# A four-layer graph network on eight cores: another static interleaving of the strands in each engine's program

## The chip, the cores and the metric

The kernel runs on all 8 cores of one Trainium2 chip. Every core runs the same program on its own 4 of 32 graphs; there is no traffic between cores. The metric is the device time of the slowest core in microseconds (us). Matmuls run on TensorE (PE), elementwise work on VectorE (DVE), ScalarE (ACT) and GpSimd (POOL); SyncE (SP) issues the DMAs.

## The reference, cut to what matters

Four graph layers follow one another, each with a residual and a layer norm. x is 32 x 256 x 256 (graphs, nodes, features), adj 256 x 256.

```
x = layernorm(x + (adj @ x) @ W0 + b0)                  # L0
h = x                                                   # L1: three gated steps
for _ in range(3):
    av = concat(adj @ h, adj @ h)
    z  = sigmoid(av @ w3.T + b3 + h @ u3.T + bu3)
    r  = sigmoid(av @ w4.T + b4 + h @ u3.T + bu3)
    hv = tanh(av @ w5.T + b5 + (r * h) @ u5.T + bu5)
    h  = (1 - z) * h + z * hv
x = layernorm(x + h)
x = layernorm(x + attention(x, mask=-1e9*(1-adj) added, Wq, Wk, Wv, Wo))        # L2: 8 heads of 32
x = layernorm(x + o + layernorm(o) * gamma + beta)               # L3: o = attention(x, mask=adj != 0)
```

## The kernel before

A core's 4 graphs are cut into two threads of 2 graphs (512 rows) each, called 0 and 1 here and in the table of orders. Thread 0 has its own SBUF buffers and four PSUM banks, thread 1 has its own too, so that one thread's matmuls can run while the other waits for DVE or ACT. Products in f16 are split into a high and a low part (`_hi`, `_lo`), and the low part of a matrix is made by DVE from the high part that ACT has rounded.

Each engine's program is written out without loops or branches. `whole` (from line 1003 on) walks over a string of the table `ORDER` (line 89), one string for each engine. A piece such as `0*18` means: the next 18 slots of strand 0. The strands are

- `w`: weight preparation. On ACT, slot k rounds matrix k of the list adjT, w0, u3, w4, w3, w5, u5, q2, k2, v2, o2, q3, k3, v3, o3 to `W_hi`. On DVE, slots 1 to 3 and 5 to 16 make the matching `W_lo` (line 1070), slot 4 adds bias vectors, and slot 17 (lines 1074 to 1079) builds the two attention masks `neg_mask` and two scaled biases from the last big load. On POOL, slot 0 builds the identity, and slots 1 to 3 add the two halves of w4, w3 and w5.
- `0`, `1`: the two threads. A thread's slots go through L0 and the three gated steps (`pe_a`, `act_a`, `dve_a`, `pool_a`, `sp_a`) and then the two attention layers outside their score loops (`pe_b` and so on). Many slots are empty on a given engine.
- `s0`, `s1`: the score units of a thread, 16 in each attention layer. PE multiplies q and k for two heads (line 470), DVE adds the mask and takes the minimum (line 840), ACT takes the exponential (line 623).
- `t0`, `t1`: the turns. PE transposes a unit's probabilities (line 500), and DVE or ACT copies them to SBUF as `pt` (lines 866, 644); at the end of a half, DVE takes the reciprocal of the sums (line 853) and PE spreads it.
- `v0`, `v1`: the value products (line 522), the product with the reciprocals, called `on` (line 883), and its split into `q_hi` and `q_lo` (lines 655, 658, 887, 685).

Every slot carries its own semaphore waits. An engine works strictly in the order of its string, so a slot whose wait is not yet met holds up all that stands behind it, of either thread.

The steps that the text speaks of: in L0 a thread's DVE makes `af_lo` from PSUM (line 685), and PE then multiplies with w0 (line 257, `bank<-W_hi,af_hi`), which needs the `W_lo` of w0. Layer norms run as statistics on DVE (lines 670, 674), a power on POOL (lines 902, 904), and a normalise pair on DVE (line 681). In a gated step, ACT makes `tr`, `tz` and `tv` (lines 565, 575, 580), POOL makes `keep` in two operations for each half (lines 931, 936), and DVE makes `tv`, then the new state `hF` (lines 746, 752). `rh_lo` (line 685) feeds the last products of the step. After the third step PE transposes `hF` (line 309). In the last layer norms of L3, DVE works through lines 776, 784, 670 and 681 for each half of a thread, and POOL adds line 957.

```python
for part in ORDER[name].split():
    who, n = part.split("*")
    for k in range(done.get(who, 0), done.get(who, 0) + int(n)):
        if who == "w":
            prepare(eng, k)
        else:
            strand, i = (slot, who) if len(who) == 1 else ({"s": scores, "t": turns, "v": values}[who[0]], who[1])
            strand(eng, TH[int(i)], k)
    done[who] = done.get(who, 0) + int(n)
```

Of the kernel before, what the change touches and what calls it, by code (L numbers as in the profile page):

```python
# [86 lines left out]


ORDER = dict(
    tensor="""w*1 0*18 1*6 0*13 1*12 0*26 1*13 0*16 1*42 0*48 1*48 0*48 1*20 0*9 1*15 0*12 1*13 0*11 1*8 0*4 1*1 0*5 s0*1  # L90
        0*3 s0*1 1*12 s0*1 1*8 s0*1 t0*2 1*3 s0*1 t0*2 1*3 s0*1 1*1 t0*4 s0*1 1*2 s0*1 s1*1 t0*2 v0*1 s0*1
        v0*2 s1*1 t0*4 s0*1 1*3 s0*1 s1*1 t0*2 1*3 s0*1 s1*1 s0*1 v0*2 s1*1 t0*2 s0*1 t1*4 s1*1 t0*2 t1*2 t0*2
        s1*1 s0*1 v0*2 t1*2 t0*2 s1*1 t0*2 v0*2 s0*1 t1*4 s1*1 v1*1 t0*4 s1*1 v0*2 v1*2 t0*4 s1*1 v0*2 t1*2
        v1*2 t1*2 s1*1 t0*2 v0*2 s1*1 t1*4 s1*1 v1*2 t1*4 s1*1 0*18 s1*1 v1*2 0*3 t1*4 v1*2 t1*6 v1*4 0*13
        t1*2 0*15 1*21 0*2 s0*1 0*3 s0*1 0*3 1*12 s0*1 1*1 t0*2 s0*1 1*9 t0*2 s0*1 1*2 t0*2 s0*1 1*3 t0*2 s0*1
        1*1 v0*2 s0*1 t0*4 s1*1 s0*1 v0*2 1*2 s0*1 s1*1 t0*4 1*3 s1*1 1*3 s1*1 s0*1 s1*1 t1*4 s0*1 s1*1 t1*2
        t0*2 s1*1 t0*2 s0*1 t1*2 v0*2 s1*1 v1*2 s0*1 t1*4 s1*1 t0*4 s0*1 v0*2 t0*2 t1*2 s1*1 v1*4 s1*1 t1*2
        t0*2 v0*2 s1*1 s0*1 t1*2 s1*1 v0*2 t0*2 t1*2 t0*4 v0*2 t1*2 s1*1 v1*2 t0*2 v0*2 s1*1 t1*6 v1*2 s1*1
        0*18 v1*2 t1*4 0*3 t1*4 v1*4 1*21 0*26 1*26 v0*1 v1*1""",
    scalar="""0*1 w*1 0*1 w*1 0*4 1*1 0*3 1*5 w*1 1*3 0*36 w*4 0*9 1*21 0*3 1*4 0*6 1*8 0*12 1*15 w*1 0*6 1*6 w*1 1*18 0*45  # L100
        1*27 0*3 1*21 0*31 w*4 0*11 1*21 w*1 1*7 w*1 0*22 1*14 0*23 s0*1 1*22 s0*2 1*8 s0*1 1*6 s0*1 t0*6 s0*3
        t0*6 s0*2 s1*2 1*9 s0*1 s1*1 t0*6 s1*3 s0*1 t1*6 t0*6 s0*2 s1*1 s0*2 t0*6 t1*6 s1*3 v0*8 s1*1 t0*6
        t1*6 v0*8 s1*3 t1*6 s1*2 t1*6 0*34 v1*8 t1*6 0*8 v1*8 0*12 s0*1 0*3 1*34 s0*2 1*8 s0*1 1*3 t0*6 s0*2
        1*3 s0*2 t0*6 s0*1 s1*2 1*6 s0*1 1*3 s1*4 s0*1 t0*6 t1*6 s1*2 s0*2 t1*6 t0*6 s1*2 s0*2 v0*8 s0*1 t0*6
        t1*6 s1*3 t0*6 t1*6 v0*8 v1*8 s1*3 t1*12 v1*8 0*44 1*44""",
    vector="""w*1 0*1 w*1 0*11 w*1 1*2 0*12 1*7 0*3 1*3 0*10 1*6 w*1 1*3 0*11 w*3 1*1 w*1 1*5 0*12 w*1 1*10 0*15 1*11 0*6
        1*9 0*3 1*27 0*40 1*9 0*5 1*12 0*3 1*22 0*9 1*2 0*3 1*3 w*2 0*18 w*3 0*13 1*12 0*12 1*9 w*2 1*6 0*9
        1*3 w*2 1*13 0*8 1*5 0*6 1*6 s0*1 1*1 s0*1 0*3 s0*1 1*9 s0*1 t0*2 1*8 s0*1 t0*2 1*3 s0*1 t0*4 s0*1 1*3
        s0*1 s1*1 t0*2 s0*1 s1*1 s0*1 t0*4 s0*1 s1*1 t0*3 s0*1 s1*1 1*3 s0*1 s1*1 s0*1 t1*2 s1*1 t1*2 t0*3
        s1*1 t0*2 v0*7 s0*1 t1*4 s1*1 t0*4 s1*1 s0*1 t0*2 t1*2 s1*1 t0*7 s1*1 t1*6 s1*1 t1*1 v0*1 s1*1 v0*7  # L110
        t1*3 s1*1 v0*1 t1*2 s1*1 v1*7 0*21 s1*1 0*3 t1*6 0*6 t1*6 0*1 t1*1 0*9 v1*9 0*14 1*25 s0*1 1*6 s0*1
        0*3 s0*1 1*9 s0*1 t0*3 s0*1 1*8 t0*2 s0*1 1*3 s0*1 t0*4 s0*1 t0*2 s1*1 s0*1 1*3 s0*1 s1*1 t0*6 s1*1
        t0*1 1*3 s1*1 s0*1 s1*1 t1*3 s1*1 s0*1 t1*2 s1*1 s0*1 t1*4 s1*1 s0*1 t0*5 t1*2 s1*1 s0*1 s1*1 t0*4
        v0*7 s1*1 t1*7 s1*1 s0*1 t0*2 v0*1 s1*1 t0*7 t1*3 s1*1 t1*2 v1*7 v0*7 s1*1 v0*1 v1*1 t1*6 0*21 s1*1
        t1*4 0*3 t1*3 0*10 v1*7 0*1 v1*1 0*2 1*21 0*1 1*13 0*4 1*2 0*1 1*7 0*4 1*4 t0*1 t1*1""",
    gpsimd="""0*2 w*1 0*23 1*2 w*3 1*23 0*45 1*45 0*48 1*48 0*66 1*71 0*65 1*60 0*61 1*61 0*7 1*7""",
    sync="""w*1 0*85 1*85 0*48 1*48 0*84 1*79 0*1 1*6 0*57 1*57 0*41 1*42 0*1""")

# [1044 lines left out]
```

How the kernel before makes its waits and increments, by code:

```python
        def weights(pe, m):  # L223
            pe.wait_ge(w_lo_s, MI[m] + 1)
# [93 lines left out]
        def pe_a(pe, T, k, part):  # L318
            s, c = step_of(k)
            if k in (0, 1) and part == 0:
                weights(pe, "adjT")
                pe.wait_ge(T.S["xn_lo"], k + 1)
                for t in range(KT):
                    last = adj_product(T, t, k, T.xn_hi, T.xn_lo)
                    if k == GRAPHS - 1:
                        last.then_inc(T.S["fill_x"], 1)
            if k in (4, 5) and part == 0:
                if k == 4:
                    weights(pe, "w0")
                    pe.wait_ge(T.S["af_lo"], 2)
                by_node(T.Y, "w0", (T.af_hi, T.af_lo), k - 4).then_inc(T.S["fill_y"], 1)
            if k == 9 and part < KT:
                if part == 0:
                    pe.wait_ge(id_s, 2)
                    pe.wait_ge(T.S["a_ln"], 4)
                to_features(T.X, T.x1, part).then_inc(T.S["fill_x"], 1)
            if s is None:
                return
            t = c % 2
            if s == 0 and c in (2, 4, 6, 8, 10) and part == 0:
                weights(pe, {2: "u3", 4: "w4", 6: "w3", 8: "w5", 10: "u5"}[c])
            if c in (0, 1) and part == 0:
                if s == 0:
                    pe.wait_ge(T.S["hn_lo"], c + 1)
                elif c == 0:
                    pe.wait_ge(T.S["hn_hi_t"], 16 * KT * s)
                    pe.wait_ge(T.S["hn_lo_t"], 16 * KT * s)
```

## Time and profile before

| what | value |
| --- | --- |
| two timed runs | 291.15 and 305.53 us, median 298.34 us |
| the profiled execution, own time | 290.99 us |
| its span on the slowest core (core 1) | 289.2 us |
| spans of the 8 cores | 285.7 to 289.2 us |
| instructions on core 1 | 5958 |
| busy share of the span: PE, DVE, ACT, POOL | 84%, 83%, 55%, 29% |
| granted clock of PE, mean over core 1's span | 0.944 |

Busy time is the sum of an engine's instructions on core 1. The granted clock is a share of full speed: 1.00 is 2.4 GHz, 0.50 is 1.2 GHz. In a timeline row the figure in brackets is the time that the engine sat idle before the row's first instruction, and behind the arrow stands what ended it. Times inside the execution count from the span's start; the execution's own time is 1.8 us longer than the span.

### The profile page before, as it was taken

Reading aid. Unit: us, or ns where it says so; the run is one execution under the profiler, and the core shown is the slowest. Engines: PE = TensorE matmul, PEld = TensorE weight load, DVE = VectorE, ACT = ScalarE, POOL = GpSimd, SP = SyncE. Lnnn points to the kernel's source line nnn. Section 1 sums busy time; section 2 is a strip of 40 time slices with the busy share of each in tenths; the row PEclk is TensorE's granted clock in tenths of the full one; section 3 lists DMA queues with packets and bytes.
Section 4 is the critical chain, followed back from the end, with each engine's and each line's share of the span. In section 5 each row is a group of like instructions: output and inputs, shape, how many; then the busy total and the mean of one; then the engine's idle time right before and its main releaser. Section 6 shows DMA issues by size and latency. Waiting matters only on the chain. (4 is left out here: it accounts for less than half of the span.)

```text
span 289.2 us, 5958 instructions; the slowest of 8 cores (285.7 to 289.2 us)
## 1 busy us (share of the span) xinstructions
...
## 2 busy tenths in 40 slices
...
GB/s 160 284 344 141 0 3 0 0 37 39 73 0 39 36 36 39 0 1 0 110 93 145 40 56 2 2 2 5 97 122 118 70 35 3 2 3 2 0 36 109
DMA packets 18381, 16.51 MB, mean 57 GB/s; under 512 B 9904, under 2 KB 16176, under 8 KB 18224
## 3 DMA queue, kind: packets, MB, share of 16 engines
...
q8 instruction: 17, 0.28, 0.4%
q14 instruction: 12, 0.10, 0.1%
...
## 5 line engine op out<-in xcount | busy, mean ns | idle before, releaser
L623 ACT ACTIVATE p_sb<-sp,s_min 128x256 f32<-128x256 f32 x128 | 63.3, 499 | 5.5 <-PE bank L500 4.1
L840 DVE CUSTOM_DVE_ANT_0 sp<-bank,neg_mask 128x256 f32<-128x256 f32 x128 | 47.9, 420 | 2.6 <-issue 1.4
L500 PE MATMUL bank<-ident,p_sb 128*128 128x128 f32 x256 | 35.9, 277 | 0.9 <-ACT pt L644 0.5
L902 POOL TENSOR_SCALAR veB<-mvB 128x2 f32<-128x2 f32 x12 | 3.1, 260 | 103.4 <-DVE mvB L674 103.1
L866 DVE COPY pt<-bank 128x512 f32<-128x512 f32 x48 | 32.0, 684 | 1.0 <-PE bank L500 0.9
L931 POOL TENSOR_TENSOR keep<-tz,hF 128x512 f32<-128x512 f32 x12 | 17.9, 1495 | 47.7 <-ACT tz L575 47.7
L500 PEld LDWEIGHTS bank<-ident,p_sb 128*128 128x128 f32 x256 | 28.5, 141 | 5.7 <-issue 2.0
L262 PE MATMUL bank<-af_hi,W_hi 128*128 128x512 f16 x72 | 27.3, 379 | 0.0
L263 PE MATMUL bank<-af_hi,W_lo 128*128 128x512 f16 x72 | 27.3, 379 | 0.0
L470 PE MATMUL bank<-ks,qs 96*128 96x256 f16 x128 | 23.5, 274 | 2.5 <-DVE s_min L840 1.6
L623 ACT ACTIVATION_READ_ACCUMULATOR p_sb<-sp,s_min 128x1 f32 x128 | 24.5, 192 | 0.0
L267 PE MATMUL bank<-af_lo,W_hi 128*128 128x512 f16 x72 | 21.9, 380 | 0.5 <-DVE af_lo L685 0.3
L746 DVE SCALAR_TENSOR_TENSOR tv<-tz,tv 128x512 f32<-128x512 f32 x12 | 11.9, 996 | 11.5 <-ACT tv L580 11.5
L522 PE MATMUL bank<-pt,v 128*32 128x128 f32 x512 | 19.9, 277 | 1.6 <-DVE pt L866 1.3
L255 PE MATMUL bank<-W_hi,xn_hi 128*128 128x256 f16 x64 | 18.3, 286 | 2.0 <-DVE W_lo L1070 2.0
L936 POOL TENSOR_TENSOR keep<-hF,keep 128x512 f32<-128x512 f32 x12 | 19.6, 1634 | 0.9
L256 PE MATMUL bank<-W_lo,xn_hi 128*128 128x256 f16 x64 | 18.3, 286 | 0.0
L257 PE MATMUL bank<-W_hi,xn_lo 128*128 128x256 f16 x64 | 18.2, 284 | 0.0
L565 ACT ACTIVATE tr<-bank,bias 128x512 f32<-128x512 f32 x12 | 8.2, 686 | 17.4 <-PE bank L267 17.3
L522 PEld LDWEIGHTS bank<-pt,v 128*32 128x32 f32 x512 | 12.6, 109 | 7.1 <-issue 5.8
L470 PEld LDWEIGHTS bank<-ks,qs 96*128 96x128 f16 x128 | 10.5, 98 | 9.8 <-DVE s_min L840 5.3
L685 DVE TENSOR_TENSOR af_lo<-bank,af_hi 128x512 f16<-128x512 f32 x16 | 10.7, 686 | 6.0 <-ACT af_hi L558 3.3
...
## 6 DMA issues: line engine op xcount, KB each, us to landing
...
```

What stands on the lines that cost most here:

```text
L255: nc.tensor.matmul(o, lh, rh_, start=start, stop=False, skip_group_check=more)
L256: nc.tensor.matmul(o, lh, rl, start=False, stop=False, skip_group_check=more)
L262: nc.tensor.matmul(bank[t][:, :], w(m)[0][:, k, c], hi[:, k, :], start=start, stop=False, skip_group_check=more)
L263: return nc.tensor.matmul(bank[t][:, :], w(m)[1][:, k, c], hi[:, k, :], start=False, stop=stop, skip_group_check=more)
L267: return nc.tensor.matmul(bank[t][:, :], w(m)[0][:, k, t * P:t * P + P], lo[:, k, :], start=False, stop=stop, skip_group_check=more)
L470: last = nc.tensor.matmul(T.SC[:, j * N:(j + 1) * N], T.qs[:, h, r * P:(r + 1) * P], T.ks[:, h, b * N:(b + 1) * N], start=True, stop=True)
L500: last = nc.tensor.transpose(bank[:, i * P:(i + 1) * P], T.p_sb[:, u % 3, j, m * P:(m + 1) * P], ident[:, :])
L522: last = nc.tensor.matmul(T.OB[c:c + HD, r * P:(r + 1) * P], T.v_32[:, b * KT + m, h * HD:(h + 1) * HD], T.pt[:, u % RING, i * P:(i + 1) * ...
L623: nc.scalar.activation(T.p_sb[:, u % 3, j, :], T.sp[:, u % 3, j, :], ACT.Exp, bias=T.s_min[:, u % 3, j:j + 1], scale=-1.0, accum_out=T.sum ...
L840: V.tensor_tensor_reduce(out=T.sp[:, u % 3, j, :], in0=T.SC[:, j * N:(j + 1) * N], in1=neg_mask[:, L, r % KT, :], scale=1.0 / (WS * WS), s ...
L866: V.tensor_copy(T.pt[:, u % RING, :], T.PT[v % 2][:, :]).then_inc(T.S["pt_dve"], 1)
L936: G.tensor_tensor(T.keepb[:, t, :], T.hF[:, t, :], T.zhb[:, t, :], ALU.subtract).then_inc(T.S["keep"], 1)
```

## The change

Only the five strings of `ORDER` change. The slots, their instructions, their waits, the buffers and the order of the slots inside each strand are the same; what changes is how the strands are interleaved on each engine. The first piece of the tensor string and of the vector string:

```diff
 ORDER = dict(
-    tensor="""w*1 0*18 1*6 0*13 1*12 0*26 1*13 0*16 1*42 0*48 1*48 0*48 1*20 0*9 1*15 0*12 1*13 0*11 1*8 0*4 1*1 0*5 s0*1
+    tensor="""w*1 0*18 1*15 0*13 1*3 0*26 1*13 0*12 1*8 0*4 1*31 0*21 1*3 0*27 1*48 0*48 1*20 0*9 1*15 0*12 1*13 0*11
...
-    vector="""w*1 0*1 w*1 0*11 w*1 1*2 0*12 1*7 0*3 1*3 0*10 1*6 w*1 1*3 0*11 w*3 1*1 w*1 1*5 0*12 w*1 1*10 0*15 1*11 0*6
+    vector="""w*1 0*1 w*1 0*1 w*1 0*10 1*1 0*9 1*1 0*3 1*10 0*13 w*3 1*6 0*11 1*4 w*1 1*5 w*1 1*7 0*9 w*1 0*6 1*3 0*12
```

The table has one line less, so an instruction's line number in the changed kernel is one lower than before.

The first place is the start of DVE's program. The second `W_lo<-raw_a,W_hi` below is the low part of w0; `af_lo` belongs to thread 0. Before:

```order
L685 TENSOR_TENSOR xn_lo<-rows_0,xn_hi 128x512
L685 TENSOR_TENSOR af_lo<-bank_0,af_hi 128x512
L685 TENSOR_TENSOR af_lo<-bank_1,af_hi 128x512
L1070 SCALAR_TENSOR_TENSOR W_lo<-raw_a,W_hi 128x512
L685 TENSOR_TENSOR xn_lo<-rows_1,xn_hi 128x512 x2
L704 SCALAR_TENSOR_TENSOR rows_0<-bank_2,rows_0 128x512
```

The same place in the changed kernel:

```order
L684 TENSOR_TENSOR xn_lo<-rows_0,xn_hi 128x512
L1069 SCALAR_TENSOR_TENSOR W_lo<-raw_a,W_hi 128x512
L684 TENSOR_TENSOR af_lo<-bank_0,af_hi 128x512
L684 TENSOR_TENSOR af_lo<-bank_1,af_hi 128x512
L684 TENSOR_TENSOR xn_lo<-rows_1,xn_hi 128x512
L703 SCALAR_TENSOR_TENSOR rows_0<-bank_2,rows_0 128x512
```

The low part of w0 moved ahead of both `af_lo`, and thread 1's second `xn_lo` moved behind thread 0's residual. On POOL the identity (`w` slot 0) moved ahead of the sum `rows<-rows,rep`.

The second place is on DVE, at the end of the gated steps. Before, the masks (`w` slots 16 and 17) stand between thread 1's last `rh_lo` and its `tv` and `hF`:

```order
L685 TENSOR_TENSOR rh_lo<-tr,rh_hi 128x512
L1070 SCALAR_TENSOR_TENSOR W_lo<-raw_b,W_hi 128x512
L1074 TENSOR_SCALAR neg_mask<-raw_b 128x512
L1075 TENSOR_SCALAR neg_mask<-raw_b 128x512
L1076 TENSOR_SCALAR bias<-bias_in 128x2
L1077 TENSOR_SCALAR bias<-bias_in 128x2
L1079 TENSOR_SCALAR neg_mask<-neg_mask 128x512
L746 SCALAR_TENSOR_TENSOR tv<-tz,tv 128x512
L752 SCALAR_TENSOR_TENSOR hF<-keep,tv 128x512
```

In the changed kernel the same stretch of thread 1 reads:

```order
L684 TENSOR_TENSOR rh_lo<-tr,rh_hi 128x512 x2
L684 TENSOR_TENSOR xf_lo<-bank_0,xf_hi 128x512
L684 TENSOR_TENSOR xf_lo<-bank_1,xf_hi 128x512
L745 SCALAR_TENSOR_TENSOR tv<-tz,tv 128x512
L751 SCALAR_TENSOR_TENSOR hF<-keep,tv 128x512
```

The masks moved 21 non-empty slots forward, into thread 0's third gated step, between its second `af_lo` and its first `tr<-tr,hF`.

The third place is on DVE, in the last quarter of L3. `on` and `q_lo` are thread 1's, `rows_0` is thread 0's. Before:

```order
L776 SCALAR_TENSOR_TENSOR rows_0<-rows_0,mvB,rep 128x256 x2
L784 SCALAR_TENSOR_TENSOR rows_0<-rows_0,rsB 128x256 x2
L883 TENSOR_TENSOR on<-bank_3,rb 128x512
L670 BN_STATS stB<-rows_0 128x6 x2
L674 BN_AGGR mvB<-stB 128x2 x2
L685 TENSOR_TENSOR q_lo<-on,q_hi 128x512
```

In the changed kernel:

```order
L775 SCALAR_TENSOR_TENSOR rows_0<-rows_0,mvB,rep 128x256 x2
L684 TENSOR_TENSOR q_lo<-on,q_hi 128x512
L882 TENSOR_TENSOR on<-bank_3,rb 128x512
L783 SCALAR_TENSOR_TENSOR rows_0<-rows_0,rsB 128x256 x2
L684 TENSOR_TENSOR q_lo<-on,q_hi 128x512
L669 BN_STATS stB<-rows_0 128x6 x2
```

`on` and the last `q_lo` moved ahead of work of thread 0, and the `q_lo` of the half before came down from 11 slots higher. At the very end, the last normalise pair of thread 0 (`rows_0<-rows_0,mvB,rsB`) moved from ahead of thread 1's last line 784 to behind thread 1's last statistics.

Elsewhere: on ACT, in thread 0's first gated step, the second `tz` and both `tv` moved ahead of thread 1's `af_hi`; on PE, thread 1's first 12 products of that step moved in front of thread 0's products with `rh_lo`; in L2, on ACT and DVE, thread 1's `q_hi` and `q_lo` of its first head half moved ahead of thread 0's first work in L3; and in both score loops the `s`, `t` and `v` pieces change places by one to a dozen slots.

## Rows read from the trace of the kernel before

**Rows 1.** Spans and granted clock, slowest and fastest core

```profile
core 1: 289.2 us, clock 0.944
...
core 6: 285.7 us, clock 0.956
```

**Rows 2.** Stretches of core 1: length, then each engine's busy us, PEclk, DMA

```profile
30.00:134.00 104.00, 100.97 (x553) 53.53 (x551) 79.00 (x121) 52.60 (x90) 41.17 (x32) 0.99 0.10 21
134.00:146.10 12.10, 9.48 (x47) 5.19 (x46) 11.13 (x22) 3.44 (x5) 3.91 (x7) 0.86 0.28 93
146.10:190.00 43.90, 41.98 (x534) 30.86 (x532) 42.27 (x158) 40.00 (x138) 5.35 (x3) 1.00 0.14 48
190.00:210.60 20.60, 17.70 (x195) 11.83 (x192) 17.76 (x44) 9.11 (x23) 5.15 (x7) 1.00 0.14 47
210.60:258.00 47.40, 45.00 (x572) 34.02 (x572) 45.18 (x168) 42.23 (x145) 3.35 (x3) 1.00 0.15 49
258.00:289.20 31.20, 10.55 (x135) 8.04 (x132) 25.69 (x71) 3.58 (x11) 13.42 (x20) 0.75 0.09 34
```

**Rows 3.** Timeline of PE, 9 to 35 us: start, us, instruction, idle before

```profile
15.78 0.39 PE L255 MATMUL bank<-W_hi,af_hi 128*128 128x256 f16 x1 [4.28 <-DVE W_lo L1070]
```

**Rows 4.** Timeline of DVE, 8 to 33 us

```profile
12.36 0.69 DVE L685 TENSOR_TENSOR af_lo<-bank,af_hi 128x512 f16<-128x512 f32 x1 [0.32 <-ACT af_hi L538]
12.96 2.76 DVE L1070 SCALAR_TENSOR_TENSOR W_lo<-raw_a,W_hi 128x512 f16<-128x512 f32 x1
...
22.98 0.71 DVE L681 TENSOR_SCALAR rows<-rows,mvA,rsA 128x256 f32<-128x256 f32 x2
...
24.41 3.56 DVE L681 TENSOR_SCALAR rows<-rows,mvA,rsA 128x256 f32<-128x256 f32 x2
...
31.25 1.28 DVE L685 TENSOR_TENSOR hf_lo<-bank,hf_hi 128x512 f16<-128x512 f32 x2
```

**Rows 5.** Timeline of POOL, 0 to 34 us

```profile
12.84 2.34 POOL L915 TENSOR_TENSOR rows<-rows,rep 128x1024 f32<-128x1024 f32 x1 [12.41 <-DMA rep<-in_row_vecs]
...
24.21 2.34 POOL L915 TENSOR_TENSOR rows<-rows,rep 128x1024 f32<-128x1024 f32 x1
...
30.74 1.71 POOL L1092 TENSOR_TENSOR raw_a<-raw_a 128x512 f32<-128x512 f32 x1
```

**Rows 6.** Timeline of PE, 46.5 to 54 us

```profile
49.85 0.39 PE L267 MATMUL bank<-rh_lo,W_hi 128*128 128x512 f16 x1 [1.28 <-DVE rh_lo L685]
```

**Rows 7.** Timeline of ACT, 44 to 56 us

```profile
53.53 0.60 ACT L558 ACTIVATE af_hi<-bank 128x512 f16<-128x512 f32 x1 [6.79 <-PE bank L257]
54.03 0.68 ACT L575 ACTIVATE tz<-bank,bias 128x512 f32<-128x512 f32 x1
```

**Rows 8.** Timeline of DVE, 126 to 149 us

```profile
132.26 0.42 DVE L1074 TENSOR_SCALAR neg_mask<-raw_b 128x512 f32<-128x512 f32 x1
...
134.28 1.38 DVE L1079 TENSOR_SCALAR neg_mask<-neg_mask 128x512 f32<-128x512 f32 x1
135.58 1.75 DVE L746 SCALAR_TENSOR_TENSOR tv<-tz,tv 128x512 f32<-128x512 f32 x1
...
138.83 0.69 DVE L752 SCALAR_TENSOR_TENSOR hF<-keep,tv 128x512 f32<-128x512 f32 x1
```

**Rows 9.** Timeline of PE, 133 to 149 us

```profile
139.58 0.66 PE L309 MATMUL bank<-ident,hF 128*128 128x128 f32 x4 [2.62 <-DVE hF L752]
```

**Rows 10.** Timeline of DVE, 198 to 213 us

```profile
201.85 1.63 DVE L887 SCALAR_TENSOR_TENSOR q_lo<-on,bias_in,q_hi 128x512 f16<-128x512 f32 x1
...
205.05 0.75 DVE L887 SCALAR_TENSOR_TENSOR q_lo<-on,bias_in,q_hi 128x512 f16<-128x512 f32 x1 [0.79 <-ACT q_hi L655]
```

**Rows 11.** Timeline of DVE, 256 us to the end

```profile
265.31 1.93 DVE L784 SCALAR_TENSOR_TENSOR rows<-rows,rsB 128x256 f32<-128x256 f32 x2
267.17 0.68 DVE L883 TENSOR_TENSOR on<-bank,rb 128x512 f32<-128x512 f32 x1
...
281.96 0.73 DVE L681 TENSOR_SCALAR rows<-rows,mvB,rsB 128x256 f32<-128x256 f32 x2
```

51 lines of the change are left out of this document (25 added, 26 removed).

## The prediction

> **What bounds the kernel now.** I first read the spans and clocks: the cores lie between 285.7 and 289.2 us at granted clocks of 0.956 and 0.944, so one core's story holds for all [rows 1]. Then I cut core 1's span into stretches and read what each engine is busy in them [rows 2]. The reader is to see three kinds. From 30 to 134 us PE is busy for 100.97 of 104.00 us: PE sets the pace, and an order can win only what PE idles. In the two score loops, 146.1 to 190 and 210.6 to 258 us, PE is busy for 41.98 of 43.90 and 45.00 of 47.40 us, DVE for 42.27 and 45.18, ACT for 40.00 and 42.23: three engines nearly full, hardly anything to win, much to spoil. What is left is the start, the join at 134 to 146 us (PE 9.48 of 12.10), the join at 190 to 210.6 us (PE 17.70 of 20.60), and the tail from 258 us on, where DVE is busy for 25.69 of 31.20 us and PE for 10.55. Last I read the timelines at these four places for the wait that ends last, and laid the new order beside them.
>
> The change adds and removes no instruction. So its price is the sum of waits that go, less the waits that come.
>
> **The start.** PE waits 4.28 us before its products with w0 at 15.78 us, for the low part of w0 [rows 3]. That instruction starts at 12.96 us, behind both af_lo, and takes 2.76 us, until 15.72 us [rows 4], because POOL's sum over 1024 columns runs from 12.84 us for 2.34 us [rows 5]. In the new order it stands ahead of both af_lo and meets no POOL sum, for that sum still waits for its DMA until 12.84 us. What is late next is the second af_lo, done at 12.36 + 0.69 = 13.05 us [rows 4]. So PE starts its products at about 13.1 instead of 15.78 us: -2.7 us. POOL's first w4 sum now comes before the power of the layer norm, but thread 0's normalise pair, which took 3.56 us beside POOL's sums against 0.71 us alone [rows 4], meets another part of POOL's queue, not fewer sums; I give it nothing. Bounds: nothing survives (0), or the pair too runs free (-2.7 - 2.85 = -5.5). I take -2.7, since from 30 us on PE runs nearly without a break and carries a shift on.
>
> **The first gated step.** PE waits 1.28 us for rh_lo at 49.85 us [rows 6]. Now 12 products of thread 1 stand ahead of that wait, and by their inputs they are ready. In return DVE has thread 1's hf_lo between thread 0's two rh_lo, so the second rh_lo may again be caught behind a POOL sum. ACT's second tz, which stood behind an af_hi that waited 6.79 us and so ran at 54.03 us [rows 7], moves up by some 7 us; thread 0's state is ready earlier than PE can use it, which covers thread 1's two last product groups being put behind four groups of thread 0. Bounds 0 and -1.28; I take -0.7.
>
> **The join at 134 us.** PE waits 2.62 us at 139.58 us for thread 1's hF [rows 9], done at 138.83 + 0.69 = 139.52 us. DVE spends the time from 132.26 to 134.28 + 1.38 = 135.66 us, 3.4 us, on masks and biases ahead of tv [rows 8]; POOL's keep sums stretch them, for a neg_mask takes 0.42 us free and 1.38 us beside such a sum. In the new order they lie in thread 0's third step. There tr is delayed by about 1 us plus thread 1's hf_lo, and its products come several us later in PE's queue, with other product groups as cover; if that cover were gone, it would cost PE that 1 us. At the join, tv then waits for ACT and for keep. Gain: between 1.0 (POOL's last keep holds hF up) and 3.4 (all of DVE's work), or 4.8 if the half-speed piece goes too, since the mean clock of this stretch is 0.86 and (1 - 0.86) x 12.1 = 1.7 us of full speed were missing, 1.4 of which I count. I take the wait with a little of the clock, -3.0. The clock is not the same on all cores, so I take no more.
>
> **The join at 190 us.** A q_lo of thread 1 takes 1.63 us at 201.85 us, and the last one starts only at 205.05 us after 0.79 us of idle time for ACT's q_hi; thread 0's q_lo for L3 stands behind it [rows 10]. Moved up, the first costs 0.75 us: -0.9. Of the idle 0.79 I take 0.2: -1.1 in all. Bounds 0 and -1.7.
>
> **The tail.** Thread 1's `on` at 267.17 us stands behind a pair of thread 0 that takes 1.93 us [rows 11]. The new order puts `on` first (-1.9), but adds a q_lo of 0.68 us ahead of it, and the pair, which takes between 0.88 and 1.93 us, now lies between `on` and the last q_lo, partly beside ACT's q_hi of 0.66 us: 0.2 of it shows. That leaves -1.0. At the very end a normalise pair of 0.73 us [rows 11] moves into the time in which DVE waits for POOL's last power: -0.7. Together -1.7, bounds 0 and -2.6.
>
> **The score loops.** Of 91.3 us PE is idle for (43.90 - 41.98) + (47.40 - 45.00) = 4.3 us [rows 2]: no order wins more. The nearest row for a worse fit is the stretch of 190 to 210.6 us, with PE busy for 17.70 / 20.60 = 0.859 of it. 86.98 us of products at that share need 101.3 us: +10.0. Reading the places, I find value products put in pairs and score units moved by one to three places, each with its inputs made earlier on DVE. I take +1.7, a sixth of the way up, which is a choice; the bounds are -4.3 and +10.0.
>
> **The sum.** -2.7 - 0.7 - 3.0 - 1.1 - 1.7 + 1.7 = -7.5 us. The profiled execution took 290.99 us, span 289.2 and 1.8 around it, so 290.99 - 7.5 = 283.5 us. The median of the two runs shown, 298.34, lies between 291.15 and 305.53; the lower run agrees with the profiled execution, and my number is for that level.
>
> **A rule against the change.** The pair of DVE that took 0.71 us at 22.98 us took 3.56 us at 24.41 us, when POOL's sum over 1024 columns began at 24.21 us; hf_lo, which reads PSUM, took 1.28 us for two at 31.25 us, just as ever, beside POOL's sum from 30.74 us [rows 4, 5]. The Trainium skill says why, in "SBUF — State Buffer", section "SBUF: two separate sides": VectorE and GpSimd share a pair of SBUF ports that one instruction holds to its end, and a VectorE instruction that needs it waits as a whole. By that rule it is the new neighbours that count, not the number of instructions, and the trace agrees (0.71 against 3.56 us). It is the first rival.
>
> **The rivals.**
>
> *New collisions with POOL.* Four W_lo (q2, k2, v2, o2) move into the time of the first gated steps, and keep sums run there. Each W_lo reads two SBUF tensors, as did the one that took 2.76 us [rows 4]; beside a keep sum, tv took 1.75 us against the 0.69 us of hF [rows 8], 1.06 us more. If all four collide and each pushes what PE waits for, that is +4.2 us, and the 0.7 of the first step goes: 283.5 + 4.9 = 288.4 us. Against it: PE's products of the other thread lie beside such delays, and W_lo collide before as well.
>
> *The clock.* PE could run a part of the stretch after 30 us at 1.2 GHz, because its products now come earlier in a start in which it still idles between groups. The join shows the price: 1.7 us of full speed missing [rows 2]. That gives 285.2 us. For it speaks that the mean clock differs between cores (0.944 and 0.956 [rows 1]) under one program; against it, that PE idles less in the new start.
>
> *The gain is given back in the score loops.* If they fall to the share 0.859, the +10.0 takes the place of +1.7: 290.99 - 9.2 + 10.0 = 291.8 us, no change.
>
> *Slower.* In the score loops DVE serves both threads in one fixed order; where it stands at the copy or score of one thread whose transposes or scores PE has put behind the other thread's, both engines idle. At the join of 134 us, where the threads wait for each other like that, PE is busy for 9.48 / 12.10 = 0.783. At that share the loops need 86.98 / 0.783 = 111.1 us, +19.8: 290.99 - 9.2 + 19.8 = 301.6 us. It decides the sign from a share of about 0.866 down, where the loops cost 9.2 more, and passes 2% at 0.82. Against it: after each loop step I find no product whose inputs stand far behind in DVE's or ACT's new order.
>
> **How the numbers follow.** My forecast, 283.5 us with an own range of 281 to 286, gets 0.60; new collisions 0.16; the clock 0.08; given back 0.10; slower 0.06. Within 2% is about what a measurement of this kernel can tell from no change; 2% below 291.0 is 285.2 us. Of the forecast's 0.60, 0.53 lies below that, and half of the clock case: 0.57 faster. Slower by over 2% is the last case, 0.06; the rest, 0.37, is the same. The low end adds to the forecast the missing loop price and the free normalise pair in part: 279.8. The high end takes in the third rival, 291.8. That leaves out some 0.06 above and a few hundredths below.
>
> **What would show it.** In the profile of the changed kernel, right would be: PE's first products with w0 at about 13 us and the wait of 4.28 us gone; no wait of PE for hF longer than 0.5 us at the join, and the masks in about 1.5 us of DVE some 25 us earlier; thread 0's first score product about 6 us earlier than now; `on` ahead of line 783; PE busy for 0.93 or more of both score loops. Wrong would be: new waits of PE for rh_lo or af_lo between 30 and 130 us that sum to over 2 us; a score loop below 0.90; or savings at the start that are gone by 35 us because thread 0's normalise pair ends as late as before.

## The result and the profile after

The ratio of the changed kernel to the kernel before is 0.9521, with a 95% interval of 0.9491 to 0.9551. That is 14 us of 291, where 7.5 were forecast; the changed kernel's lower executions took 276.45, 277.4 and 277.55 us, under the range's low end of 279.8. The median of its 11 executions, 299.65 us, says otherwise only because in most of them some cores ran at a granted clock near 0.87, as four do in the profiled one; the ratio and all that follows leave such cores out.

Spans and clocks of the profiled execution of the changed kernel, to be laid beside [rows 1]; the undisturbed cores are 0, 1, 4 and 5:

```profile
core 0: 273.6 us, clock 0.964
core 1: 273.6 us, clock 0.960
...
core 7: 297.7 us, clock 0.860
```

To find the time, I cut core 0 of both kernels at the same PE instructions (a: thread 0's first product of the gated steps to thread 1's second product group; b: to thread 0's first product with `hf_hi` in the second step; c: to its first products of L2; d: the join; e: the first score loop; f: the join at 190 us; g: the second loop; h: the tail, to DVE's last instruction). The windows of core 0 before; columns as in [rows 2]:

```profile
31.92:51.38 19.46, 18.18 (x106) 10.04 (x104) 14.73 (x31) 9.36 (x17) 5.04 (x6) 1.00 0.00 1
51.38:70.64 19.26, 18.68 (x105) 9.73 (x102) 13.26 (x16) 10.70 (x18) 8.90 (x6) 1.00 0.14 29
70.64:132.91 62.27, 61.05 (x324) 31.26 (x323) 47.39 (x71) 31.32 (x52) 25.00 (x19) 1.00 0.13 26
132.91:143.79 10.88, 7.91 (x46) 4.20 (x44) 10.19 (x19) 3.44 (x5) 3.39 (x4) 1.00 0.25 84
143.79:186.70 42.91, 41.16 (x525) 30.13 (x525) 41.71 (x159) 38.95 (x134) 5.68 (x4) 1.00 0.17 55
186.70:208.51 21.81, 18.65 (x203) 12.49 (x200) 18.97 (x46) 10.30 (x28) 5.15 (x7) 1.00 0.13 44
208.51:254.90 46.39, 44.01 (x563) 33.13 (x563) 44.11 (x167) 41.25 (x140) 3.24 (x3) 1.00 0.15 50
254.90:285.12 30.22, 12.38 (x146) 9.26 (x142) 26.68 (x73) 4.60 (x15) 13.43 (x20) 0.75 0.06 23
```

The same places on core 0 after:

```profile
29.73:47.75 18.02, 17.95 (x105) 10.23 (x105) 14.18 (x34) 11.20 (x20) 6.81 (x8) 1.00 0.01 1
47.75:65.92 18.17, 18.17 (x103) 9.96 (x102) 12.61 (x18) 9.56 (x16) 6.22 (x5) 1.00 0.16 30
65.92:126.03 60.11, 60.11 (x323) 31.67 (x322) 46.58 (x71) 30.40 (x50) 25.09 (x20) 1.00 0.15 27
126.03:134.18 8.15, 7.79 (x46) 4.19 (x44) 7.50 (x16) 3.44 (x5) 0.88 (x2) 1.00 0.34 112
134.18:176.66 42.48, 40.66 (x522) 29.85 (x521) 41.79 (x159) 38.84 (x132) 5.68 (x4) 1.00 0.17 55
176.66:197.22 20.56, 18.84 (x206) 13.06 (x204) 17.59 (x45) 10.43 (x29) 4.88 (x7) 1.00 0.14 47
197.22:241.54 44.32, 43.23 (x558) 32.41 (x559) 43.22 (x167) 41.22 (x141) 3.46 (x4) 1.00 0.16 53
241.54:270.27 28.73, 12.01 (x146) 9.40 (x146) 26.61 (x73) 4.71 (x15) 14.18 (x20) 0.78 0.05 17
```

The reader is to see two things. Every stretch got shorter, the loops e and g too. And in a, b and c PE's busy time itself fell, from 18.18 + 18.68 + 61.05 = 97.91 to 96.23 us, with the same instructions at the same full clock. The timeline of PE before says why, around a wait for `af_lo`:

```profile
104.63 0.38 PE L263 MATMUL bank<-af_hi,W_lo 128*128 128x512 f16 x1
104.84 0.38 PE L267 MATMUL bank<-af_lo,W_hi 128*128 128x512 f16 x1
105.54 0.39 PE L267 MATMUL bank<-af_lo,W_hi 128*128 128x512 f16 x1 [0.32 <-DVE af_lo L685]
105.77 0.38 PE L262 MATMUL bank<-af_hi,W_hi 128*128 128x512 f16 x1
```

In a stream these matmuls start every 0.21 us and each is shown as 0.38 long, the next one overlapping it. At a break nothing overlaps the last: 0.70 us pass between two starts, of which 0.49 is lost but only 0.32 shown as idle. By starts, core 0 before has ten breaks in a to c that cost some 4.7 us, of which 3.08 is idle time in the windows; after, one of 0.24 is left. The Trainium skill says in "Perfetto Trace Analysis", section "Identifying the Most-Contended Engine", that TensorE's matmul busy share is not a good measure of how close a kernel is to roofline, because matmuls are pipelined. The 1.6 us that the busy share hides here agree.

### The profile page after: what moved, and what is told of

It reads as the page before. It is cut to its first block and busy times, and to the rows that moved or that the text cites. A ratio compares the mean times of both kernels' runs of the same rounds, so it can differ in the third digit from the quotient of the medians.

```text
span 297.7 us, 5958 instructions; the slowest of 8 cores (272.9 to 297.7 us)
## 1 busy us (share of the span) xinstructions
PE 263.6 (89%) x2148; PEld 167.4 (56%) x2148; DVE 225.6 (76%) x605; ACT 162.0 (54%) x424; POOL 78.4 (26%) x85
## 5 line engine op out<-in xcount | busy, mean ns | idle before, releaser
L499 PE MATMUL bank<-ident,p_sb 128*128 128x128 f32 x256 | 38.4, 288 | 0.2
L499 PEld LDWEIGHTS bank<-ident,p_sb 128*128 128x128 f32 x256 | 30.8, 147 | 4.8 <-issue 1.8
L262 PE MATMUL bank<-af_hi,W_lo 128*128 128x512 f16 x72 | 31.3, 435 | 0.0
L261 PE MATMUL bank<-af_hi,W_hi 128*128 128x512 f16 x72 | 31.3, 434 | 0.0
L254 PE MATMUL bank<-W_hi,xn_hi 128*128 128x256 f16 x64 | 20.3, 317 | 6.3 <-DVE hf_lo L684 3.2
L266 PE MATMUL bank<-af_lo,W_hi 128*128 128x512 f16 x72 | 25.1, 435 | 0.0
L684 DVE TENSOR_TENSOR af_lo<-bank,af_hi 128x512 f16<-128x512 f32 x16 | 10.8, 690 | 16.4 <-ACT af_hi L557 12.8
L745 DVE SCALAR_TENSOR_TENSOR tv<-tz,tv 128x512 f32<-128x512 f32 x12 | 8.3, 692 | 19.2 <-ACT tv L579 18.8
L579 ACT ACTIVATE tv<-bank,bias 128x512 f32<-128x512 f32 x12 | 8.2, 687 | 25.7 <-PE bank L266 25.7
L256 PE MATMUL bank<-W_hi,xn_lo 128*128 128x256 f16 x64 | 20.1, 314 | 0.0
L935 POOL TENSOR_TENSOR keep<-hF,keep 128x512 f32<-128x512 f32 x12 | 17.2, 1435 | 0.9
```

Of the source, the lines that this page charges most:

```text
L254: nc.tensor.matmul(o, lh, rh_, start=start, stop=False, skip_group_check=more)
L256: return nc.tensor.matmul(o, ll, rh_, start=False, stop=stop, skip_group_check=more)
L261: nc.tensor.matmul(bank[t][:, :], w(m)[0][:, k, c], hi[:, k, :], start=start, stop=False, skip_group_check=more)
L262: return nc.tensor.matmul(bank[t][:, :], w(m)[1][:, k, c], hi[:, k, :], start=False, stop=stop, skip_group_check=more)
L266: return nc.tensor.matmul(bank[t][:, :], w(m)[0][:, k, t * P:t * P + P], lo[:, k, :], start=False, stop=stop, skip_group_check=more)
L499: last = nc.tensor.transpose(bank[:, i * P:(i + 1) * P], T.p_sb[:, u % 3, j, m * P:(m + 1) * P], ident[:, :])
```

## The experiments

All kernels but two differ from before or after in `ORDER` alone. The table has PE's stretches on core 0, as differences of starts in each run's timeline; its undisturbed cores agree to 0.4 us, mostly to 0.1, except in a behind the changed start, in d and h (up to 1.1 us), and in c of weights_only (66.9 to 68.3). after_warm and warm16 stand further down.

| run | a | b | c | d | e | f | g | h | ratio to before, 95% |
| --- | --- | --- | --- | --- | --- | --- | --- | --- | --- |
| before | 19.46 | 19.26 | 62.27 | 10.88 | 42.91 | 21.81 | 46.39 | 30.22 | 1 |
| after | 18.01 | 18.18 | 60.11 | 8.14 | 42.48 | 20.56 | 44.32 | 28.73 | 0.9521 |
| start_only | 20.95 | 19.26 | 62.25 | 11.89 | 42.88 | 21.72 | 46.38 | 29.59 | 0.9939 (0.9903 to 0.9976) |
| steps_only | 18.02 | 18.18 | 60.11 | 8.17 | 42.91 | 21.79 | 46.39 | 30.21 | 0.9735 (0.9697 to 0.9774) |
| loops_only | 19.44 | 19.26 | 62.24 | 10.90 | 42.47 | 21.58 | 44.19 | 30.76 | 0.9924 (0.9892 to 0.9957) |
| tail_only | 19.45 | 19.26 | 62.25 | 11.89 | 42.90 | 21.80 | 46.39 | 27.76 | 0.9930 (0.9903 to 0.9958) |
| join190_only | 19.45 | 19.26 | 62.25 | 10.93 | 42.91 | 21.01 | 46.56 | 30.21 | 0.9975 (0.9947 to 1.0002) |
| no_start | 18.02 | 18.17 | 60.11 | 8.15 | 42.48 | 20.56 | 44.34 | 28.88 | 0.9559 (0.9524 to 0.9594) |
| first_step | 18.01 | 18.18 | 61.76 | 11.89 | 42.88 | 21.77 | 46.40 | 29.75 | 0.9893 (0.9844 to 0.9942) |
| first_pe | 18.15 | 19.25 | 62.27 | 11.89 | 43.00 | 21.78 | 46.42 | 30.22 | 0.9985 (0.9959 to 1.0010) |
| first_act | 19.45 | 18.17 | 61.77 | 10.93 | 42.92 | 21.77 | 46.38 | 30.22 | 0.9974 (0.9947 to 1.0000) |
| first_dve | 20.40 | 19.26 | 62.26 | 11.89 | 42.90 | 21.81 | 46.40 | 29.74 | 1.0038 (1.0011 to 1.0065) |
| weights_only | 17.75 | 18.75 | 67.13 | 8.24 | 42.90 | 21.82 | 46.40 | 30.21 | 0.9993 (0.9968 to 1.0018) |
| threads_only | 19.63 | 18.18 | 63.08 | 10.52 | 42.92 | 21.75 | 46.42 | 30.22 | none; lowest time 290.68 us |
| weights_late | 17.75 | 18.75 | 63.53 | 8.51 | 42.91 | 21.83 | 46.39 | 30.22 | 0.9857 (0.9832 to 0.9882) |
| steps_nomask | 18.01 | 18.18 | 60.11 | 10.89 | 42.91 | 21.77 | 46.38 | 29.76 | 0.9811 (0.9758 to 0.9863) |
| two_values | 19.46 | 19.27 | 62.26 | 11.89 | 42.90 | 21.79 | 45.46 | 30.21 | 0.9974 (0.9951 to 0.9998) |
| after_pool | 18.02 | 18.17 | 60.11 | 8.20 | 42.48 | 20.52 | 44.34 | 28.12 | 0.9549 (0.9527 to 0.9571) |

What is the program's repeats to a tenth or two. What does not: thread 0's first step product starts between 29.9 and 33.2 us on the eight cores of before, and d takes 10.9 us on five of its cores and 11.9 on three, under one program. The granted clock goes with it: d's window has 1.00 on core 0 and 0.86 on core 1, where PE runs at 1.2 GHz (0.50) from 141 to 144 us, behind the wait for `hF` [rows 9].

### One part at a time

**start_only**

```diff
 vector (and likewise the first pieces of tensor, scalar, gpsimd)
-w*1 0*1 w*1 0*11 w*1 1*2 0*12 1*7 0*3 1*3 0*10
+w*1 0*1 w*1 0*1 w*1 0*10 1*1 0*9 1*1 0*3 1*10 0*13
```

> All five strings as before, but the piece up to about 35 us as in the changed kernel (w0's low part ahead of both af_lo, the identity ahead of the first bias sum on POOL, the first slots of thread 1 moved). Theory: the start is worth 2.2 us on core 0, as measured between the two traces at thread 0's first step product (31.92 to 29.73 us), and PE carries it to the end, so 291.0 - 2.2 = 288.8 us, ratio 0.992. The prediction's own term was -2.7: 288.3 us, 0.991. Rival: PE's small waits between 50 and 134 us (rh_lo, af_lo, hF) are set by DVE and POOL, not by PE's start, so the saving is eaten by 134 us and the time stays at 291, ratio 1.00. Second rival: an earlier start alone gives the phase that makes those waits vanish, then -2.2 - 3.2 = -5.4 us, 285.6 us, 0.981.

0.9939, -1.8 us: less than what the start brings forward. Thread 0's first step product starts at 28.7 us in the mean of the cores against 31.3 before, which is the -2.7 forecast. But a takes 20.5 to 21.0 us on five cores, where all took 19.46 before. Cores 0 and 6 show the cause. Both wait equally long for the same thing; PE's row on each:

```profile
29.08 0.37 PE L255 MATMUL bank<-W_hi,xn_hi 128*128 128x256 f16 x1 [3.21 <-DVE hf_lo L685]
```

```profile
29.05 0.27 PE L255 MATMUL bank<-W_hi,xn_hi 128*128 128x256 f16 x1 [3.22 <-DVE hf_lo L685]
```

and the windows behind it, core 0 and core 6 (length, PE busy, granted clock):

```profile
29.08:34.00 4.92, 4.92 (x28) 0.68 0.00 0
```

```profile
29.05:34.00 4.95, 4.95 (x35) 1.00 0.00 0
```

One program, one wait, and one core goes on at 1.2 GHz (0.50) for part of the stretch while the other has 2.4 GHz throughout. Core 6 takes 17.87 us for a: the two breaks for `rh_lo` (0.12 and 1.46 us), which core 0 still has, are gone there too. So the earlier start can end them by itself where the clock holds, and it did on one core of eight.

**no_start**: the changed kernel with the first pieces of before, the diff above read backwards.

> The changed kernel with the order of before up to about 35 us; the counterpart of the run with the start alone. Theory: the start brings thread 0's first step product forward by 2.7 us on average (31.3 to 28.6 us), but behind a wait of 3.2 us PE then runs at 1.2 GHz on most cores and the next stretch takes 20.5 instead of 18.0 us; what is left is about 1.2 us, so this kernel stands at 0.9521 + 0.004 = 0.956. Rival, the prediction's term whole: 0.9521 + 0.0093 = 0.961.

0.9559: as the theory has it, the start is worth 0.0038 x 291 = 1.1 us inside the changed kernel. The intervals of the two ratios overlap, so the ratios alone do not show it; the traces agree. With the changed start, the first step product comes 2.7 us earlier in the mean, but a takes 19.7 to 20.6 us on three of the four undisturbed cores and 18.0 on core 0, 1.7 us more in the mean than the 18.0 that all eight take without it. Of 2.7 us, 1.0 is left. PE on core 1 of the changed kernel, at 1.2 GHz behind its wait of 3.21 us (columns as in [rows 2], 0.50 is the clock):

```profile
27.66:33.00 5.34, 5.34 (x25) 3.75 (x26) 2.75 (x8) 0.62 (x2) 0.00 (x0) 0.50 0.00 0
```

**steps_only**: the changed order from 35 to about 130 us.

> All strings as before up to about 35 us and from the last state of the third gated step (about 126 us) on; between them as in the changed kernel: the threads' interleaving in the gated steps, the places of the weights' low parts and the masks. Theory: this stretch holds three gains, the first step (-1.4 us), the eight small waits of PE for rh_lo, af_lo and hF that are gone (-3.2 us; the prediction gave them nothing), and at the join the masks (-2.7 us): together -7.3 us, 283.7 us, ratio 0.975. Rival, the prediction's reading: -0.7 and -3.0 and nothing for the rest, 287.3 us, 0.987. Rival: the small waits are gone only because the start comes earlier; then -4.1 us, 286.9 us, 0.986, and the profile shows waits of 0.2 to 1.2 us for rh_lo and af_lo as before.

0.9735, -7.7 us: the theory, to 0.4 us. The small breaks are gone without the earlier start: by starts, one of 0.23 us is left in a to c.

**loops_only**

> Only the two score loops (about 146 to 190 and 210 to 258 us) and the softmax units that open them have the changed order; all else as before. Theory, from the shifts between the two traces (-0.6 us over the first loop, -1.5 us over the second): -2.1 us, 288.9 us, ratio 0.993. Rival, the prediction's term: +1.7 us, 292.7 us, 1.006. Rival: the loops only gain where they begin in the state that the changed join leaves, and are neutral alone: 291.0 us, 1.00.

0.9924, -2.2 us: the loops gain on their own, -0.44 in e and -2.20 in g; h gives 0.5 back on core 0. **tail_only** and **join190_only** are the same for their stretches.

> Only what follows the last score loop (the last values, on, q_lo and the last layer norms) has the changed order. Theory, from the two traces (-12.79 us at the end of the second loop, -14.84 us at DVE's last operation): -2.0 us, 289.0 us, ratio 0.993. The prediction's term: -1.7 us, 289.3 us, 0.994. Rival: the tail gains nothing by its own order, as it only follows a loop whose last units end in another order: 291.0 us, 1.00.

> Only the stretch between the two score loops (about 190 to 210 us: on ACT and DVE, thread 1's q_hi and q_lo of its first half and the last pieces of the loop; PE's own order is untouched) has the changed order. Theory: PE's way from thread 1's fifteenth score unit to thread 0's first score unit of L3 takes 21.81 us before, 21.58 with the changed loops alone and 20.5 in the changed kernel, so 1.0 us is this part's own: 290.0 us, ratio 0.9965. The prediction's term was -1.1. Rival: the gain needs the loop that ends in another order, and alone there is none: 1.000.

The tail alone gives -2.0 us, the join at 190 us -0.7, with an interval that takes in no change: f falls by 0.80 and g rises by 0.17. In f the moved `q_lo` takes 0.66 us at 196.68 us, where it took 1.63 before. The five parts together, -1.8 - 7.7 - 2.2 - 0.7 - 2.0 = -14.4 us, agree with the whole, 14 us, within their intervals (about 1 us each).

### Inside the steps

**first_step**, and the same order given to one engine at a time:

```diff
 tensor
-0*26 1*13 0*16 1*42 0*48
+0*26 1*13 0*12 1*8 0*4 1*34 0*48
 scalar
-w*4 0*9 1*21 0*3 1*4 0*6 1*8 0*12 1*15 w*1
+w*1 0*14 w*4 0*12 1*25 0*6 w*1 0*12 1*11
 vector
-1*3 0*10 1*6 w*1 1*3 0*11 w*3 1*1 w*1 1*5 0*12 w*1 1*10 0*15 1*11 0*6
+1*3 0*10 w*3 1*6 0*11 1*4 w*1 1*5 w*1 1*7 0*9 w*1 0*6 1*3 0*12 1*11 0*6
```

> As before, but with the changed order from about 35 to 52 us (the first gated step alone: the threads and the four low parts that fall there). Theory: PE's way from thread 0's first step product to thread 1's second slot of that step falls from 19.46 to 18.0 us as in the run with all steps changed, and nothing after it changes: -1.45 us, 289.5 us, ratio 0.995. The prediction's term was -0.7. Rival: the stretches behind wait for the same DVE and POOL work anyway and take the gain back: 291.0 us, 1.00.

> As before, but PE alone has the changed order in the first gated step: thread 1's product slot of 12 matmuls (number 38) stands ahead of thread 0's first products with rh_lo. Theory: the slot fills the two breaks of 0.13 and 1.46 us at 46.9 and 48.6 us, which is all that the first stretch (19.46 us) loses; it falls to about 18.0 us and the ratio is 0.995. Rival: DVE and ACT, unchanged, come later to thread 1, and the break only moves behind the slot: 19.4 us, ratio 1.00. In neither case does PE's next stretch (19.26 us) change.

> As before, but ACT alone has the changed order up to the second gated step: thread 0's second tz and its tv ahead of thread 1's af_hi, and the fourth to ninth W_hi moved. Theory: the second tz, 7 us earlier, starts POOL's second keep pair at 46 instead of 53.5 us, and thread 0's hF is free of it: the breaks of the next two stretches (19.26 and 62.27 us, 1.6 us in all) go, the first stays: ratio 0.995. Rival: the keep pair, earlier, holds DVE's port while thread 0's second rh_lo waits, and the break at 48.6 us grows by up to 1.6 us: 1.00 or more.

> As before, but DVE alone has the changed order in the first gated step: the low parts of w4, w3 and w5 ahead of thread 1's second half, thread 1's hf_lo between thread 0's two rh_lo, one more low part ahead of them. Theory: thread 0's first rh_lo is made before POOL's keep pair begins (0.68 instead of 1.7 us), the second beside it; PE's break of 1.46 us shrinks to about 0.8: ratio 0.998. Rival: the low parts that stand ahead hold both rh_lo up, and the break grows: 1.003 or more.

The first step's order gives -3.1 us, twice what I expected, because it also shortens b and c. PE's moved slot alone takes 1.3 us off a and nothing elsewhere; ACT's order, with the earlier `tz`, takes 1.09 off b and 0.50 off c and nothing off a; DVE's order alone costs 0.94 in a. On ACT it is the chain that I expected: POOL's second `keep` pair begins at 49.41 us, right behind the first, where it waited until 53.49 us before, and the next pair of `rh_lo` takes 0.69 and 1.35 us in place of 2.36 with a wait of PE behind it. The ACT edit moves some `W_hi` as well; the two were not tried apart. Windows from a to c of first_pe, then of first_act (PE busy, granted clock):

```profile
32.53:50.68 18.15, 18.04 (x107) 1.00 0.00 1
50.68:69.93 19.25, 18.68 (x104) 1.00 0.14 29
69.93:132.20 62.27, 61.05 (x324) 1.00 0.13 26
```

```profile
33.43:52.88 19.45, 18.17 (x106) 1.00 0.00 1
52.88:71.05 18.17, 18.17 (x104) 1.00 0.21 37
71.05:132.82 61.77, 60.68 (x323) 1.00 0.12 24
```

The ratio of first_pe, 0.9985, shows less than its 1.3 us of 291. In its trace d takes 11.9 us on five cores, where it was three before; that this is the reason is not shown.

**weights_only, threads_only, steps_nomask**: DVE's pieces at the place that decides, weights_only against before.

```diff
 vector
-1*12 0*3 1*22 0*9 1*2
+1*12 0*3 1*3 w*2 1*19 0*9 1*2
...
-1*2 0*3 1*3 w*2 0*18 w*3 0*13 1*12
+1*2 0*3 w*2 1*3 0*31 1*12
```

> Threads interleaved as before on every engine; only the weights' slots on ACT and DVE (W_hi from the fourth on, their W_lo, the masks) stand where the changed kernel has them. Theory A, the small waits of PE before 134 us come from where W_lo stand on DVE (in front of rh_lo, af_lo and tv, beside POOL's keep): then -1.45 -1.08 -2.16 us are nearly all found here, with the join's -2.7: -7.4 us, 283.6 us, 0.975. Theory B, they come from the interleaving of the threads on PE, ACT and DVE, and the weights matter for the join alone: -2.7 us, 288.3 us, 0.991. Theory C, with the old interleaving the low parts collide with what PE waits for, so that the early waits get longer by up to 1 us each: -2.7 + 2 to 4 us, 290 to 292 us, 1.00.

> The other half: threads in the gated steps interleaved as in the changed kernel, the weights' slots and the masks where they were before (masks and four low parts again between thread 1's last rh_lo and its hF, or shortly before). Theory B: the ten breaks of PE between 32 and 133 us, 4.7 us together, are gone here: -4.7 us, 286.3 us, 0.984, and the join takes 10.9 us or more as before. Theory A: at most -1.5 us, 289.5 us, 0.995.

Neither half gives anything, and both together give 7.7 us. a to d sum to 111.87 us before, to 111.87 with the weights alone and 111.41 with the threads alone, and to 104.48 with both. As sums, theories A and B both fall, and C has the number of weights_only. By stretches each is right in part: the weights alone do take 1.71 us off a, 0.51 off b and 2.64 off d, much as A has it, and lose it all in c, which rises by 4.86; the threads alone take 1.08 off b, as B has it, and 0.4 off d, and lose 0.8 in c and 0.2 in a. And C's collision comes neither in the early waits nor at up to 1 us each, but in c, with waits of 2.12 and 1.28 us. With the weights alone, DVE does this in thread 1's second step:

```profile
92.76 3.43 DVE L1070 SCALAR_TENSOR_TENSOR W_lo<-raw_b,W_hi 128x512 f16<-128x512 f32 x2
96.12 3.41 DVE L685 TENSOR_TENSOR rh_lo<-tr,rh_hi 128x512 f16<-128x512 f32 x2
```

while POOL holds it up in the same run:

```profile
92.17 1.80 POOL L931 TENSOR_TENSOR keep<-tz,hF 128x512 f32<-128x512 f32 x1 [9.97 <-ACT tz L575]
94.05 1.60 POOL L936 TENSOR_TENSOR keep<-hF,keep 128x512 f32<-128x512 f32 x1
95.61 1.70 POOL L931 TENSOR_TENSOR keep<-tz,hF 128x512 f32<-128x512 f32 x1
```

and PE waits behind it, and then runs at a granted clock of 0.59 from 100 to 104 us:

```profile
97.92 0.39 PE L267 MATMUL bank<-rh_lo,W_hi 128*128 128x512 f16 x1 [2.12 <-DVE rh_lo L685]
99.59 0.39 PE L267 MATMUL bank<-rh_lo,W_hi 128*128 128x512 f16 x1 [1.28 <-DVE rh_lo L685]
```

With both halves (steps_only), thread 0's two `hf_lo` stand earlier, DVE reaches the same two low parts 0.7 us before `keep` begins, and they slip through:

```profile
87.03 1.29 DVE L1070 SCALAR_TENSOR_TENSOR W_lo<-raw_b,W_hi 128x512 f16<-128x512 f32 x2
88.24 3.43 DVE L685 TENSOR_TENSOR rh_lo<-tr,rh_hi 128x512 f16<-128x512 f32 x2
```

```profile
87.76 1.68 POOL L931 TENSOR_TENSOR keep<-tz,hF 128x512 f32<-128x512 f32 x1 [9.11 <-ACT tz L575]
```

Here `rh_lo` takes its 3.43 us early enough that PE does not wait. With the threads alone three low parts stand in front of thread 0's `tv` and `hF` of the third step and take 4.02 us at 111.7 us beside `keep` (a break of PE of 1.63 us at 118.6 us), and one stands ahead of thread 1's first rows (a break of 1.85 us at 43.8 us); a third break of 1.2 us comes at 127.7 us. The 1.29 against 3.43 us again agree with the port that is locked for a whole instruction (the Trainium skill, "SBUF — State Buffer", section "SBUF: two separate sides").

> As the run with all steps changed, but the last low part and the masks (the slots 16 and 17 of the weights on DVE) stay between thread 1's last rh_lo and its tv and hF. Theory: the join alone loses its gain, 2.7 us of it: 283.6 + 2.7 = 286.3 us, ratio 0.984; PE from thread 0's last products to its first score product takes 10.9 us again instead of 8.17. The prediction's bounds for the masks were 1.0 to 4.8 us. Rival: the join gains mainly because the threads arrive differently; then 284.6 us or less, 0.978.

0.9811, and d takes 10.89 us instead of 8.17: the last low part and the masks are worth 2.7 us in d, all of the join's gain on core 0. PE's wait for `hF` there was 2.63 us before (138.29 us) and is gone in the changed kernel. With the masks put back, PE waits 1.10 us for `hF` and 0.85 and 0.21 us for `xf_lo`. On all eight cores d takes 10.8 to 10.9 us in this run.

**weights_late**: the two low parts behind `rh_lo`.

```diff
 vector (against weights_only)
-1*12 0*3 1*3 w*2 1*19 0*9
+1*12 0*3 1*9 w*2 1*13 0*9
```

> As the run with the weights alone at their new places, but the two low parts that stood on DVE between thread 1's two tr and its two rh_lo of the second step stand behind the rh_lo. Theory (a port held by POOL's keep): there they took 3.43 us beside keep instead of 1.29 us, and pushed the rh_lo by as much, for which PE then waited 2.12 and 1.28 us and ran at a lower clock (0.59 from 100 to 104 us) afterwards. Now PE's stretch from 69 to 131 us falls from 67.1 to about 62.3 us: -4.8 us, ratio to before 0.983. Rival: DVE simply has more to do in that stretch, and the next wait takes the place of this one: above 0.993.

0.9857: one moved pair wins 4.0 us over weights_only. It still takes 3.43 us beside `keep`, but nothing that PE needs stands behind it. c falls to 63.5, not 62.3; what holds the remaining 1.2 us was not traced, and the rival may be right in that part.

### The loops and the start again

**two_values**

```diff
 tensor
-s0*1 s1*1 t1*4 s0*1
+s0*1 v0*2 s1*1 t1*4 s0*1
...
-s0*1 t1*2 s1*1 v0*2
+s0*1 v0*2 t1*2 s1*1
```

> As before, but on PE alone, in the second score loop, two pieces move: thread 0's value product number 20 ahead of thread 1's score unit 20 (the place of a wait of 0.79 us for s_min, 229.5 us), and number 26 ahead of thread 1's spreading of the reciprocals (a wait of 0.84 us for rec, 245.1 us). Theory: the waits of PE in the loops are holes that a value product of 0.46 us can fill, and this is what the changed loops do: -0.9 us, 290.1 us, ratio 0.997. Rival: DVE, busy for 45.2 of 47.4 us, sets the loop's pace, and PE's order alone wins nothing: 1.000.

g falls by 0.9 us on every core, by moving two pieces of value products (`v0*2`) on PE alone; the ratio is 0.9974. So DVE alone does not bind the loop, as I had it in the rival; PE's waits are holes that work can fill. That is 0.9 of the 2.2 us in g. What gives the other 1.3, and the 0.4 in e, was not taken apart.

**after_pool**

```diff
 gpsimd (against the changed kernel)
-w*1 0*2 w*1 0*23 w*2 1*25
+w*1 0*2 1*2 w*1 0*23 w*2 1*23
```

> The changed kernel, with thread 1's bias sum over 1024 columns on POOL moved from behind the sums for w3 and w5 to directly behind thread 0's. Theory: that sum (2.79 us at 23.0 us) holds up thread 0's two xn_lo on DVE (4.51 us for the pair, 1.3 us when free), and hf_lo behind them, for which PE waits 2.15 to 3.2 us; without it hf_lo ends 1.2 us earlier and PE's wait shrinks by as much: ratio to before 0.948. Rival: every later POOL sum moves back by its length, collides with the same DVE instructions, and the wait stays: 0.952.

0.9549, no gain, as the rival said (against 0.9521 it is no clear loss either), but by another way. The moved sum must wait until DVE has read the rows, and thread 0's power stands behind it; POOL's timeline:

```profile
19.11 2.34 POOL L914 TENSOR_TENSOR rows<-rows,rep 128x1024 f32<-128x1024 f32 x1 [3.25 <-DVE xn_lo L684]
```

Thread 0's first step product starts 3 us later (31.7 us in the mean) and the end, by the ratios, only 0.8 us later, for a is 18.0 us on all cores.

**after_warm, warm16**

```diff
                 if s == 0:
+                    if T is TH[0] and c == 0:
+                        idle_products(T.Y[0], 40)
                     pe.wait_ge(T.S["hn_lo"], c + 1)
```

> The changed kernel plus 40 idle products of TensorE (128 columns of zeros each) into thread 0's free bank, just ahead of the wait for hf_lo in front of thread 0's first gated step (2.15 to 3.2 us of idle PE in the changed kernel); the output's arithmetic is untouched. Theory: of the start's 2.7 us gain, PE loses up to 2.5 us again on most cores, because after that wait it runs at 1.2 GHz for some 5 us (core 1: granted clock 0.50 from 27 to 33 us; the stretch from thread 0's first step product to thread 1's second slot takes 20.5 us there and 18.0 on core 0, which kept 2.4 GHz). With the wait filled, that stretch takes 18.0 us on all cores and the kernel is about 2 us faster than the changed kernel: ratio to before 0.945. Rival: the idle products only move the low clock or delay the step: 0.952 or a little over.

> As the run with 40 idle products, with 16 of them (0.85 us at full clock) in place of 40 (2.4 us). There, the stretch behind the wait took 18.0 us on all cores as expected, but PE waited later, in the first score loop, 1.44 us for a k_lo transfer that took 4.0 us to land, and the sum was no gain (0.9544). Theory: that late transfer is a chance meeting that depends on how many instructions PE's program has; with 16 idle products it does not come, and if 16 hold the clock as well, the ratio to before is 0.945. Rival: 16 products are too few, and the stretch takes 20.5 us again on most cores: 0.952. Rival: the transfer is late here as well: 0.954.

With 40 idle products the stretch behind the wait takes 18.0 us on all eight cores, with 16 on five of eight: filling the wait keeps the clock. But the ratios are 0.9544 (0.9509 to 0.9579) and 0.9539 (0.9471 to 0.9607), no better than the changed kernel. With 40, e takes 44.1 to 44.5 us instead of 42.48, as PE waits 1.4 to 1.8 us for a `k_lo` transfer, on core 1 this one, with a slowest landing of 4.0 us:

```profile
147.44 0.61 PE L471 MATMUL bank<-ks,qs 96*128 96x256 f16 x4 [1.44 <-DMA ks<-k_lo]
```

With 16, e is 42.48 and f takes 21.1 to 22.0 instead of 20.5. Why PE meets those transfers late stays open. No run beats the changed kernel.

## Why the prediction was wrong

- **The start, -2.7**: the first step product came 2.7 us earlier, as said, but the new wait for `hf_lo` (2.15 us on core 0, 3.21 on core 1) is often followed by 1.2 GHz, and some 1.1 us is left in place (1.8 alone). The step that failed here is "from 30 us on PE runs nearly without a break and carries a shift on". The rival of the clock had the mechanism, at 1.7 us, as a thing apart; it belonged into the sum.
- **The first gated step, -0.7**: 1.4 us in a, and 1.6 more in b and c that ACT's order gives. I named the earlier `tz` and gave it nothing, since thread 0's state was early enough for thread 0; but POOL's `keep` moved with it, and what stands beside `keep`.
- **"PE is busy for 100.97 of 104.00 us: PE sets the pace, and an order can win only what PE idles."** This is the first of the two steps that put the sum outside its range. By the windows 3.0 us could be won, and I counted one wait of 1.28. By starts there were 4.7, and all but 0.2 went (-1.45, -1.08 and -2.16 in a, b, c, of which -0.7 was forecast).
- **The join at 134 us, -3.0**: -2.73 on core 0, and -3.75 on cores such as core 1, where d took 11.9 us. The masks carry it, as said. The half-speed piece costs 1.0 us in d (11.9 us on core 1 against 10.9 on core 0), where I had read 1.7 us from the mean clock.
- **The join at 190 us, -1.1**: -1.25 in f, of which 0.8 is its own, by the `q_lo` as said. The 0.2 of the idle time did not come: the wait of 0.79 us for ACT's `q_hi` [rows 10] is still there.
- **The tail, -1.7**: -1.49 on core 0; alone -2.46 in h. Up to DVE's third `rows<-bank,rep` of h (270.28 us before), which waits for PE's last products, alone -1.5 and in the changed kernel -0.6, where -1.0 was forecast; behind it -0.9 in both, where -0.7 was.
- **The score loops, +1.7**: -2.5 us in e and g. This is the second step, and its sign was wrong. I read "busy for 45.00 of 47.40 us" as hardly anything to win, took a worse fit from another stretch, and did not look at which waits the new order ends.
- **New collisions with POOL** as a rival: the mechanism is real, and with the weights alone it costs 4.9 us in c, the low clock behind its waits included; in the changed kernel the threads' order steps around it. A price for each moved instruction could not show that, as the two halves are worth nothing apart.

The two failed readings make up 4.0 us in a to c and 4.2 in the loops; the start gives 1.6 back.
